# Four graph layers on one core: waits around the softmax and the norms rearranged, residual rows kept in PSUM

## What was changed

Softmax: the mask is made ahead by GpSimd and completed by one VectorE operation; the reduction writes the negated maximum; `cnt_sd` and `adj` come behind the maxima. Path chunks 0 to 3 run before v and 4 to 5 behind it, VectorE takes chunks 0 and 1 out, and the banks of the attention are other ones. Of the path chunks, 12 instead of 8 are made before the projection, 22 instead of 20 before the MLP. GpSimd waits for the last probability before its two additions, multiplies path chunks 0 to 11 by y0 there, and has 7 instead of 9 to multiply after the MLP.

Lift: it is made in two halves in two banks; ScalarE rounds, VectorE takes the remainder, and the first gathers start with the rounded part. Loop: chunk 31's four middle products are scattered already transposed into bank 0, the rest is copied out one chunk earlier by ScalarE and added by an identity matmul. Residual: xs goes into banks 4 and 5 by identity matmuls at the third step of the loop, and layers 1, 2 and 3 add to it there; statistics and centering read PSUM, `un` is made on VectorE and added by identity matmuls, and the down projection of layer 2 writes two halves of 256 columns. The weights `wo` are scaled on GpSimd. Columns are permuted on the host so that planes are contiguous; the output copies undo it, and its rows are sent in two halves from two queues.

```diff
-T_SOFT, T_ATTN, T_PROJ, T_NORM2, T_MLP, T_NORM3, T_HT = 4, 6, 8, 18, 20, 26, 28
+T_V, T_SOFT, T_ATTN, T_PROJ, T_NORM2, T_MLP, T_NORM3, T_HT = 4, 6, 8, 12, 20, 22, 26, 28
+Y0_A, Y0_B = 6, 12
...
-        by_dve = (26,)
+        by_dve = (0, 1, 26)
...
             pool.wait_ge(in_brow, 16)
+            pool.wait_ge(prob_ready, 8)
             pool.tensor_tensor(un[:, :], hn[:, :], brow[:, 0, :], ALU.add).then_inc(hb_ready, 1)
...
+            for c in range(Y0_A):
+                times_y0(c)
             root(3)
...
             act.activation(vn[:, :], P[0][:, :], ACT.Copy).then_inc(v_ready, 1)
-            tpw_out(range(0, 2))
+            tpw_out(range(0, T_V))
...
+            act.wait_ge(nscale_ready, 1)
+            for g in range(2):
+                act.wait_ge(lift_mm, g + 1)
+                act.activation(xup_hi[:, g * 256:g * 256 + 256], P[2 + g][:, 0:256], ACT.Copy,
+                               scale=nscale[:, :]).then_inc(lift_hi, 1)
...
+            act.wait_ge(scattered, EC - 1)
+            act.activation(msg[:, :, :], P[6][:, :].rearrange("p (b n) -> p b n", b=4), ACT.Copy).then_inc(msg_act, 1)
...
-            link(dve.tensor_tensor(adj[:, :], P[1][:, 0:128], ident[:, :], ALU.add))
...
-            link(dve.tensor_scalar(mask[:, :], adj[:, :], 0.5, NEG, ALU.is_lt, ALU.mult))
...
+            link(dve.scalar_tensor_tensor(out=mask[:, :], in0=P[1][:, 0:128], scalar=0.5, in1=mask[:, :],
+                                          op0=ALU.is_lt, op1=ALU.mult))
...
-                link(dve.tensor_reduce(smax[:, 4 * g:4 * g + 4], prob[:, 4 * g:4 * g + 4, :], AX.X, ALU.max))
-                dve.tensor_scalar(smax[:, 4 * g:4 * g + 4], smax[:, 4 * g:4 * g + 4], -1.0, None,
-                                  ALU.mult).then_inc(max_ready, 1)
+                dve.tensor_reduce(smax[:, 4 * g:4 * g + 4], prob[:, 4 * g:4 * g + 4, :], AX.X, ALU.max,
+                                  negate=True).then_inc(max_ready, 1)
...
+            def relu_banks(made, relu_ready):
+
+                for g in range(2):
+                    dve.wait_ge(made, g + 1)
+                    dve.bn_stats(stats[:, g, :], P[4 + g][:, 0:256]).then_inc(dve_chain, 1)
+                chained[0] += 2
+                dve.wait_ge(dve_chain, chained[0])
+                stat(2)
+                for g in range(2):
+                    dve.tensor_scalar(hn[:, g * 256:g * 256 + 256], P[4 + g][:, 0:256], mv[:, 0:1], 0.0,
+                                      ALU.subtract, ALU.max).then_inc(relu_ready, 1)
...
-            residual(3, down2_mm, 2)
...
-            relu_center(1)
+            relu_banks(down2_mm, relu3_ready)
...
+            paths(range(0, T_V))
             pe.wait_ge(in_wv, 16)
...
-            paths(range(0, T_SOFT))
-            pe.wait_ge(v_ready, 1)
-            pe.wait_ge(counts_ready, 1)
+            paths(range(T_V, T_SOFT))
+            pe.wait_ge(counts_ready, 2)
...
+                    for g in range(2):
+                        pe.matmul(P[4 + g][:, 0:256], ident[:, :], xs[:, g * 256:g * 256 + 256], start=True, stop=False,
+                                  skip_group_check=True)
...
-                    pe.matmul(P[6][:, :], oh[:, c, :].bitcast(f32), p[:, 1:5, :].rearrange("p q u -> p (q u)"),
-                              start=False, stop=True, skip_group_check=True).then_inc(scattered, 1)
+                    for q in range(4):
+                        pe.matmul(P[0][:, q * 128:(q + 1) * 128], p[:, 1 + q, :], oh[:, c, :].bitcast(f32),
+                                  start=q == 0, stop=False, skip_group_check=True)
...
+            pe.wait_ge(un_ready, 1)
+            for g in range(2):
+                pe.matmul(P[4 + g][:, 0:256], ident[:, :], un[:, g * 256:g * 256 + 256], start=False, stop=False,
+                          skip_group_check=True)
...
-                down_block(j, F2B, hid2_hi, hid2_lo, l2w2_hi, l2w2_lo, 3, down2_step, down2_mm)
+                hi, lo, w_hi = hid2_hi[j % 4][:, :], hid2_lo[j % 4][:, :], l2w2_hi[j % 4]
+                for g in range(2):
+                    out, half = P[4 + g][:, 0:256], slice(g * 256, g * 256 + 256)
+                    pe.matmul(out, lo, w_hi[:, half], start=False, stop=False, skip_group_check=True)
+                    pe.matmul(out, hi, l2w2_lo[:, j, half], start=False, stop=False, skip_group_check=True)
+                    last = pe.matmul(out, hi, w_hi[:, half], start=False, stop=False, skip_group_check=True)
...
-            keep_clock(4)
...
-            pe.wait_ge(res_ready, 2)
-            for g in range(2):
-                pe.matmul(P[5 + g][:, 0:256], ident[:, :], xs[:, g * 256:g * 256 + 256], start=True, stop=False,
-                          skip_group_check=True)
-            keep_clock(2)
-            pe.wait_ge(h_ready, 7)
+            keep_clock(7)
+            pe.wait_ge(relu3_ready, 2)
```

More of the change, by code:

```diff
@@ L236, in gnn_stack @@
         w2_rounded, w2_split = sem("w2_rounded"), sem("w2_split")
-        lift_mm, lift_ready = sem("lift_mm"), sem("lift_ready")
+        lift_mm, lift_hi, lift_ready, nscale_ready = (
+            sem(n) for n in ("lift_mm", "lift_hi", "lift_ready", "nscale_ready"))
         gsel_ready, oh_ready, ysel_ready = sem("gsel_ready"), sem("oh_ready"), sem("ysel_ready")
@@ L242, in gnn_stack @@
         gathered, t_steps, prod_ready, scattered = sem("gathered"), sem("t_steps"), sem("prod_ready"), sem("scattered")
[L243 to L247, removed]
+        msg_act, msgT_mm, msgT_dve, msgT_act = (
+            sem("msg_act"), sem("msgT_mm"), sem("msgT_dve"), sem("msgT_act"))
+        wo_ready, bd_done, l1_mm = sem("wo_ready"), sem("bd_done"), sem("l1_mm")
+        relu2_ready, cnt_ready, un_ready, relu3_ready = (
+            sem(n) for n in ("relu2_ready", "cnt_ready", "un_ready", "relu3_ready"))
+        rst_mm, rst_ready = sem("rst_mm"), sem("rst_ready")
         up2_mm, up2_act, up2_lo, l2w2_rounded, l2w2_split, down2_step, down2_mm = (
@@ L310, in _ @@
             sp.dma_start(l2w2[:, :, :], l2w2_d).then_inc(in_l2w2, 16)
-            for g in range(2):
-                half = slice(g * 256, g * 256 + 256)
-                sp.wait_ge(out_ready[g], 1)
-                sp.dma_start(out_d[:, half], un[:, half]).then_inc(out_sent, 16)
+            sp.wait_ge(out_ready[0], 2)
+            sp.wait_ge(out_ready[1], 2)
+            sp.dma_start(out_d[0:64, :], un[0:64, :]).then_inc(out_sent, 16)
             sp.wait_ge(out_sent, 32)
@@ L327, in _ @@
             pool.affine_select(out=ident[:, :], in_=ident[:, :], compare_op=ALU.not_equal, fill=1.0,
+                               base=0, pattern=[[-1, 128]], channel_multiplier=1).then_inc(consts_ready, 1)
+            pool.memset(mask[:, :], NEG).then_inc(zeroed, 1)
+            pool.wait_ge(zeroed, 2)
+            pool.affine_select(out=mask[:, :], in_=mask[:, :], compare_op=ALU.not_equal, fill=0.0,
                                base=0, pattern=[[-1, 128]], channel_multiplier=1).then_inc(consts_ready, 1)
@@ L356, in _, with times_y0 @@
             pool.wait_ge(in_brow, 16)
+            pool.wait_ge(prob_ready, 8)
             pool.tensor_tensor(un[:, :], hn[:, :], brow[:, 0, :], ALU.add).then_inc(hb_ready, 1)
             pool.tensor_tensor(xs[:, :], xs[:, :], brow[:, 1, :], ALU.add).then_inc(hb_ready, 1)
+            def times_y0(c):
+                pool.wait_ge(*taken(c))
+                pool.tensor_scalar(tpw[:, c, 128:384], tpw[:, c, 128:384], cols[:, C_Y + 4 * c:C_Y + 4 * c + 1], None,
+                                   ALU.mult).then_inc(y0_pool, 1)
+            for c in range(Y0_A):
+                times_y0(c)
             root(3)
@@ L365, in _ @@
             pool.tensor_tensor(xs[:, :], xs[:, :], xr[:, :], ALU.add).then_inc(hb_ready, 1)
+            for c in range(Y0_A, Y0_B):
+                times_y0(c)
             def select(c):
@@ L372, in select @@
                                    ALU.is_equal).then_inc(gsel_ready, WIDE)
+            pool.wait_ge(in_small, 80)
+            pool.tensor_scalar(wo[:, :, :], wo[:, :, :], (2 * MUL) ** -0.5 / AVG_NEIGH, None,
+                               ALU.mult).then_inc(wo_ready, 1)
             for g in range(2):
@@ L380, in _ @@
             for c in y0_by_pool:
-                pool.wait_ge(*taken(c))
-                pool.tensor_scalar(tpw[:, c, 128:384], tpw[:, c, 128:384], cols[:, C_Y + 4 * c:C_Y + 4 * c + 1], None,
-                                   ALU.mult).then_inc(y0_pool, 1)
+                times_y0(c)
             for c in range(EC - 1):
@@ L471, in _ @@
                 round_w2(n)
-            tpw_out(range(T_PROJ, T_NORM2 - 3))
+            tpw_out(range(T_PROJ, T_NORM2 - 2))
             act.wait_ge(hT_ready, 2)
             xn_out(C_LN2W, C_LN2B)
-            tpw_out(range(T_NORM2 - 3, T_MLP))
+            tpw_out(range(T_NORM2 - 2, T_MLP))
             for j in range(F0B):
@@ L557, in _ @@
                 for h in (hid2, hid2_hi):
```

(140 more changed lines are left out.)

63 lines of the change are left out of this document (24 added, 39 removed).

## The program it belongs to

```python
# layer 0: masked attention, then an MLP of width 2048
xn = layer_norm(h, ln1_w, ln1_b)
q, k, v = split(xn @ w_in.T + b_in)                      # 8 heads of 64
scores = q @ k.T / sqrt(64) + where(adj, 0, -1e9)        # adj: edges and the diagonal
h = h + softmax(scores) @ v @ w_out.T + b_out
x = x + h + relu(layer_norm(h, ln2_w, ln2_b) @ w1.T + b1) @ w2.T + b2
# layer 1: messages along edges; x0 is 128 wide, x1 is 128 x 3, interleaved in a row
x0, x1 = h[:, :128] @ W_up0, (h[:, 128:] as 128x3) @ W_up1
w1, w2, w3, w4 = split(MLP(edge_attr_8))                 # "paths", per edge
m0 = [w1*s0*y0, w4*dot(s1, y1)]; m1 = [w2*s0*y1, w3*s1*y0]   # s: rows of the sender
x = x + lin(segment_sum(m0, m1 by receiver)) / 10
# layer 2: relu(((1+eps)*h + sum of neighbours) @ W1 + b1) @ W2 + b2 + h, width 1024
# layer 3: z = relu(h @ W1 + b1) @ W2 + b2, width 64; x = x + z + sum of neighbours of z
```

## Baseline

| | |
|---|---|
| time, median of 3 | 175.14 us (174.23 to 175.29) |
| the profiled execution | 174.12 us, span 172.3 us |
| TensorE matmuls busy | 160.9 us (93%) |
| VectorE busy | 133.7 us (78%) |
| ScalarE busy | 119.3 us (69%) |
| GpSimd busy | 89.8 us (52%) |

### Profiler output for the unedited kernel

One profiled execution on the slowest core, in us unless ns is written; L12 is line 12 of the kernel. 1 busy time (PEld: TensorE's weight loads), 2 busy tenths in 40 slices (PEclk: granted clock), 3 DMA queues, 4 the chain that ended last, 5 costly groups with the idle time before them and its releaser, 6 DMA issues.

```text
span 172.3 us, 3259 instructions
## 1 busy us (share of the span) xinstructions
PE 160.9 (93%) x925; PEld 116.3 (67%) x925; DVE 133.7 (78%) x329; ACT 119.3 (69%) x310; POOL 89.8 (52%) x82
## 2 busy tenths in 40 slices
PE   7999996898699999989799999999999989999993
PEld 2267762554389999856477777777777757799651
DVE  1878879765329799957999999999999967676441
ACT  2464626864698777656999999999999950177100
POOL 2594396001300399639977677777767620850010
PEclk9999999789999999999999999999999999999999
DMA  5999999970499260000000390000000000000001
GB/s 135 338 393 379 424 428 426 420 235 7 146 451 340 105 243 0 0 0 6 0 0 4 61 396 34 0 0 0 0 0 4 0 0 0 0 4 0 0 0 61
DMA packets 5162, 21.72 MB, mean 126 GB/s; under 512 B 797, under 2 KB 1565, under 8 KB 3358
## 3 DMA queue, kind: packets, MB, share of 16 engines
q1 hardware_dynamic: 5054, 21.44, 32.8%
q10 hardware_dynamic: 96, 0.12, 0.3%
HBM read 21.30 MB, written 0.26 MB: 125 GB/s over the span
## 4 chain that ended last, share of the span: by engine, by line
PE 73%; ACT 7%; POOL 7%; issue 6%; DVE 5%; ACTq 0%; DVEq 0%; POOLq 0%
PE bank L1058 9%; PE bank L1021 8%; POOL tpw L382 5%; PE bank L949 5%; PE bank L1123 4%; PE bank L909 4%; PE bank L1072 3%; PE bank L1049 3%; PE bank L1050 3%; PE bank L1008 3%; PE bank L1006 3%; PE bank L1007 3%; PE bank L1069 3%; PE bank L1060 3%; PE bank L927 3%
## 5 line engine op out<-in xcount | busy, mean ns | idle before, releaser
L388 POOL TENSOR_TENSOR ac_lo<-prod,ac_hi 128x512 fp32r<-128x512 f32 x31 | 40.0, 1290 | 14.0 <-ACT ac_hi L511 14.0
L505 ACT ACTIVATE ysel<-oh,cols 128x128 f32 (+1 forms) x96 | 31.2, 391 | 0.0
L1058 PE MATMUL bank<-ysel,prod 128*128 128x384 f32 x64 | 25.9, 486 | 0.6 <-DVE prod L790 0.6
L332 POOL TENSOR_TENSOR rstd<-ve,neghalf 128x1 f32<-128x1 f32 x5 | 3.4, 686 | 40.0 <-DVE ve L586 40.0
L420 ACT ACTIVATE tpw<-bank 128x512 f32<-128x512 f32 x31 | 16.4, 598 | 6.7 <-PE bank L909 6.5
L370 POOL TENSOR_SCALAR gsel<-src_i,iota_p 128x512 fp32r<-128x512 int32 x8 | 13.2, 1670 | 13.5 <-DMA src_i<-in_srow 13.5
L511 ACT ACTIVATE ac_hi<-prod 128x512 fp32r<-128x512 f32 x31 | 19.3, 624 | 0.9 <-DVE prod L787 0.3
L1060 PEld LDWEIGHTS bank<-oh,prod 128*128 128x128 f32 x64 | 12.1, 189 | 8.5
L787 DVE TENSOR_TENSOR prod<-bank,tpw 128x384 f32<-128x384 f32 x32 | 17.4, 544 | 0.0
L1021 PEld LDWEIGHTS bank<-hT,w 128*128 128x128 f32 x128 | 16.3, 191 | 1.5 <-issue 0.4
L790 DVE TENSOR_TENSOR prod<-tdot,tpw 128x128 f32<-128x128 f32 x32 | 16.8, 526 | 0.0
(11 more groups left out here) (178 smaller groups left out, 368.7 us busy)
## 6 DMA issues: line engine op xcount, KB each, us to landing
w<-in_w SPq DMA_DIRECT2D x8, 1024.0 KB, 20.8
l2w<-in_l2w SPq DMA_DIRECT2D x2, 2048.0 KB, 9.1
wqk<-in_wqk SPq DMA_DIRECT2D x2, 1024.0 KB, 6.9
src_i<-in_srow SPq DMA_DIRECT2D x2, 1024.0 KB, 4.9
wv<-in_wv SPq DMA_DIRECT2D x1, 1024.0 KB, 10.0
wout<-in_wout SPq DMA_DIRECT2D x1, 1024.0 KB, 14.2
brow<-in_brow SPq DMA_DIRECT2D x1, 512.0 KB, 10.8
xs<-in_x SPq DMA_DIRECT2D x1, 256.0 KB, 3.4
```

Of the source, the lines that this page charges most:

```text
L388: pool.tensor_tensor(ac_lo[b][:, :], prod[b][:, 1:5, :].rearrange("p q u -> p (q u)"), ac_hi[b][:, :], ALU.subtract).then_inc(ac_left, 1)
L505: last = act.activation(ysel[k][:, m, :], one, ACT.Copy, scale=y_of(c, m + 1))
L1058: pe.matmul(P[7][:, 0:384], p[:, 0, :], ysel[k][:, :, :].rearrange("p m n -> p (m n)"), start=first, stop=last, skip_group_check=True)
```

## On the chip

New time over old: 0.9707, so faster.

| | before | after |
|---|---|---|
| time, median | 174.97 us (174.23 to 175.29) | 169.79 us (169.37 to 170.02) |
| ratio, 95% interval | | 0.9707 (0.9668 to 0.9746) |
| the profiled execution, and its span | 174.12 us, 172.3 us | 170.02 us, 168.3 us |
| VectorE, ScalarE, GpSimd busy | 133.7, 119.3, 89.8 us | 128.5, 119.7, 97.6 us |

A forecast was written before the change was run, and what follows sets the result against it. TensorE was taken to bound the kernel, 160.9 us of the 172.3 us span. The terms 3.4 + 0.9 + 0.7 + 0.7 = 5.7 us led from 175.1 us to 169.4 us, range 167.6 to 171.8 us.

The forecast's parts named there:

- the attention stage: Before the first MLP: TensorE's waits of 2.40 us and 1.48 us and smaller gaps, less the moved path pair, give 3.4 us.
- The shorter VectorE chain: Around the softmax: negation folded into the reduction and mask fused, so the exponentials should end about 2.4 us earlier.
- the prediction's bad case: Way to a slower kernel, near 175.5 us: GpSimd's earlier multiplications delay the second norm about 1.5 us, weight loads expose 4.6 us.
- Between the MLP and the loop: One path pair less before the transposes (0.7 us), fewer GpSimd multiplications before the first remainder; about 0.9 us in all.
- Behind the loop: After the loop: message copy started before the last chunk, statistics straight from PSUM, less some new TensorE work; 0.7 us.
- The last norm: Before the last norm the 0.69 us residual addition disappears, for a gain of 0.7 us.
- the output copies stay about even: At the kernel's end: the new output copies were expected to cost about the same, with no term in the sum.
- the way to end slower: 24 more weight loads of 0.19 us, all 4.6 us exposed, plus second norm delayed about 1.5 us: time near 175.5 us.

## Review

### Why the prediction was right, and where its sum was off

- **The main cause: the attention stage.** The claim was that TensorE's waits around the softmax (2.40 us for the copy of v) and in front of the MLP (1.48 us for evictions) vanish, for 3.4 of the 5.7 us expected. Both are gone: from the matmuls that count the edges to the first MLP the stage went from 28.19 to 24.40 us, a gain of 3.79 us. With everything in front of the MLP put back the kernel took 173.98 us, where the kernel before took 174.19 us beside it (ratio 0.9976, 0.9941 to 1.0011); the whole change has 0.9707.
- **Why that stage gained so much.** The prediction priced the 2.40 us wait for the copy of v as idle time. The wait also cost the clock: the granted clock was 0.50 in the windows 33 to 34 and 34 to 35 us, after TensorE had stood nearly idle. Filling the wait of the old kernel with ten dummy matmuls, with every wait left in place, took 1.44 us off the whole (172.75 against 174.19 us), and in its trace the granted clock held at 1.00. The Trainium skill, "TensorE: Matmul & The Clock Gate", The HAM clock gate, gives the array half its clock when it is idle. The windows agree on the half, 0.50 against 1.00; that a wait of 2.40 us was enough is shown by these runs.
- **The shorter VectorE chain.** That folding the negation and fusing the mask would bring the exponentials forward by about 2.4 us holds: counted from the edge counts, the last exponential ended 2.35 us earlier (28.96 us with counts at 21.27 us, where it was 30.38 us with counts at 20.34 us). That TensorE needs this holds too: with VectorE's old chain in the new order of TensorE's work the kernel took 170.92 us, 1.1 us more than the change.
- **What was missed inside the stage.** That GpSimd's earlier multiplications might delay the second norm by about 1.5 us stood only in the prediction's bad case; the sum left it out. It happened: the root started 2.5 us after its variance, and TensorE stood idle 1.43 us. With two instead of six multiplications in front of the root the kernel took 168.29 us, 1.5 us less. Four of the six took 0.92 us each, but the first two took 2.96 and 1.95 us beside VectorE's comparisons. The Trainium skill, "SBUF — State Buffer", Who interferes with whom, says that a VectorE operation with two SBUF inputs contends with a GpSimd operation that reads SBUF. The 2.96 against 0.92 us agree.
- **Luck in the 3.4 us.** With two multiplications the same stage took 22.90 us, so the 3.79 us is a gross gain of 5.29 us less 1.5 us given back to GpSimd. The sum had neither these 1.5 us nor the clock's, worth 1.5 us of the stage (28.19 to 26.69 us) in the run with dummies. The two nearly cancel, and that is why 3.4 us came so near.
- **Between the MLP and the loop** 0.9 us was expected, and 0.56 us came (0.51 + 0.10 - 0.05). The path pair taken out did let the transposes start earlier, but they then waited 0.89 us for the norm. The loop itself gained nothing: TensorE has no idle time in it to win, before or after (busy 49.00 of 49.00 us from 90 to 139 us, and 50.00 of 50.00 us from 86 to 136 us).
- **Behind the loop** 0.7 us was expected and 1.20 us came: the early copy and the statistics on PSUM save more than the identity matmuls cost; the two sides were not tried singly.
- **The last norm** was expected to give 0.7 us, and layer 2 as a whole gave 0.47 us. From the last matmul of the down projection to layer 3 the time fell by 0.74 us (3.99 to 3.25 us), as forecast; the part up to there grew by 0.27 us (12.47 to 12.74 us).
- **The step that failed: "the output copies stay about even".** The output took 4.9 us instead of 3.8 us from the last matmuls on, since both row halves wait for all four copies, which puts the last issue 0.2 us later, and land 2.4 to 2.7 us after issue instead of 1.8 us. With two plain column halves sent from one queue, the interleaving left out, the stage took 3.8 us again and the ratio went from 0.9707 to 0.9653. Of the stages that the sum lists, this one missed most between 5.7 us expected and 5.2 us measured; the larger gains in the attention stage and behind the loop covered part of it.
- **Half of the way to end slower came to pass.** It had GpSimd's delay of 1.5 us, which came, and 24 more weight loads of 0.19 us in the halved down projections, exposed for 4.6 us, which did not: a block of layer 2 repeats every 1.60 us instead of 1.59 us, so nearly all of them run beside the matmuls.

### What to carry to other kernels

Price a wait of TensorE twice, as idle time and as the lower clock that may follow it, and look at the granted clock in the windows behind it: here the clock alone was worth 1.4 us. Work moved to an idle engine must be priced at what that engine takes beside its neighbour, and must not stand in its queue in front of the one small operation that a chain waits for. Time from the last matmul to the end of the program is a stage of its own, and a new way to send the output needs its own row in the sum.

### What was not expected of the hardware

- The lower clock did not show where TensorE stood still: the granted clock was 1.00 in the wait of 2.40 us and in the first microsecond of work behind it, then 0.50 in the middle of dense work, and 0.76 in the window from 35 to 36 us, where it rose again.
- Tiny operations are not cheap beside GpSimd: a 128x4 `tensor_scalar` on VectorE took 0.58 to 1.13 us while GpSimd worked, and 0.17 us when it did not. Each slow one ended about 0.03 us after an instruction of GpSimd did: in the kernel before at 26.30 us, with GpSimd's at 26.28 us, and at 28.79 us, with GpSimd's at 28.76 us. The reductions beside them, with GpSimd at work as well, took 0.69 us as they did without it.

```profile
22.56 3.72 POOL L346 TENSOR_TENSOR hid_lo<-hid_c,hid_hi 128x512 fp32r<-128x512 f32 x3
25.72 0.58 DVE L702 TENSOR_SCALAR smax<-smax 128x4 f32<-128x4 f32 x1
27.47 1.29 POOL L359 TENSOR_TENSOR xs<-xs,brow 128x512 f32<-128x512 f32 x1
27.66 1.13 DVE L702 TENSOR_SCALAR smax<-smax 128x4 f32<-128x4 f32 x1
```

- The twelve warm-up matmuls at the program's start took 4.51 us in the profile of the kernel before and 5.30 us in that of the kernel after, from the same code, and the edge counts began 0.9 us later. One matmul took 0.63 us at first and 0.38 us later; after the change all twelve were slow, before it the last three were fast. The runs don't tell whether the change has a part in it.
